# Causal attention scores from float16 pairs, with the row scores in eight tiles of 64 rows by 32 columns

## The chip, the cores and the metric

The kernel runs on one core of one Trainium2 chip. The metric is the time of one execution on the device in microseconds (us). The kernel before takes 319.84 us, the median of three runs (319.51, 319.84 and 322.22).

## What is computed

One transformer layer on `x` of 2 x 512 tokens with 512 features, all in float32:

```
xn   = layernorm(x)
q    = (xn @ wq.T + bq)  as 32 heads of 16;   k, v = xn @ wk.T + bk, xn @ wv.T + bv  (one head of 16 for all)
attn = softmax(causal(q . k / sqrt(16))) . v, heads side by side
out  = x + attn @ wo.T + bo + ffn(xn)
ffn  = down(silu(gate(xn)) * up(xn))
```

`gate`, `up` and `down` are octonion products with ternary weights (each weight becomes -s, 0 or s), 512 to 1360 to 512 features. The scores are an inner product of length 16 between each query head and the one key head.

## The kernel before

**Precision by parts.** A float32 value is carried as a sum of bfloat16 parts. A query has three parts, a key three, and of the nine products the six largest are kept: `PAIRS` lists them as (part of q, part of k). With 16 features each, a score is one matmul over 6 x 16 = 96 rows (`BANDS`). `qstack` holds the query parts band by band and `kstack` the key parts. Two more rows (`ROWS` = 98) carry minus the row maximum of each query as two bfloat16 parts against ones in `kstack`.

**Two passes over the scores.** A group is 4 heads of one batch, so there are 16 groups (`NG`).
- Row scores (`scores_by_row`, L924): queries on the PSUM partitions, keys along the free axis, only to find each row's maximum. A block is 64 queries (`a` = 0 to 7) as two halves of 32 (`odd`), each against keys 0 to 32(2a+odd+1). The output of each of the four heads `h` takes 32 partitions, so the weights are 96 rows by 32 columns and four matmuls stand side by side in the array. Even and odd halves go to two neighbouring PSUM banks. Ahead of each score matmul, L943 puts the causal mask in by a matmul of `pick` and `maskq` (64 or 32 columns). A group has 64 mask and 64 score matmuls, in five units (`UNITS`: blocks 3 and 2; 4 and 1; 6 and 0; 7; 5) and three visits (`VISITS`: unit 0; units 1, 2; units 3, 4). VectorE reduces each block to minus its maxima (`maxima`, L715), `split_maxima` makes two parts, TensorE turns them (`turn_maxima`, L961), `copy_maxima` takes them out, and SyncE stores them to DRAM and loads them into the two extra rows of `qstack` (`load_maxima`, L265).
- Column scores (`scores_by_column`, L964): keys on the partitions, 98 rows by 128 columns, 512 query columns, ten blocks a group, in two PSUM banks in turn. ScalarE takes the exponential of each (`exponent`, L530) with an immediate scale, GpSimd clears the upper corner of diagonal blocks, and `weighted_sums` (L979, L987) multiplies with the values in float32 at 32 columns a head.

**Order of the work.** Every engine's order is written by hand with semaphores.
1. To about 45 us: layer norm, transposes, the float32 projections `project_q` (L819, eight of them) and `project_kv`; VectorE and ScalarE build the ternary matrices. Of each query tile ScalarE makes the first part (`q_first`, L405), VectorE the rest (`q_rest`, L579, eight instructions), later ScalarE the second (`q_second`) and GpSimd the third (`q_third`). SyncE stores the parts to DRAM (`store_high`, `store_low`).
2. From 45 to about 131 us: the hidden layer, `hidden` (L869, L889), 22 steps of 16 matmuls; among them the down weights are turned and the row scores of groups 0 and 1 are done (`EARLY`, `ROWS_AT`). The keys' parts are made from a DRAM round trip: `k_first`, `k_rest`, `k_cast`, `k_stack`.
3. Then 17 steps k = 0 to 16: column scores of group k at places s = 0 to 9, row scores of group k + 2 at three of these places (in steps 0 to 13; for k > 0 unit 0 behind s = 0, units 1 and 2 behind s = 3, units 3 and 4 behind s = 6), the turn of the maxima of group k + 1 behind s = 3 and with it the sums of group k - 1. The down projection (L919) fills the places of steps 0 to 12, two matmuls each, and the output projection (L1003, float32) those of 12 to 16. Column score s waits for the exponential two places before.

SyncE's queue in this stage: in step k it waits for all column scores of group k - 1, issues the six loads of `load_stack(k+3)` (L260), and then waits for the maxima of group k + 1, stores them (L267), waits for the store and loads them (L270). Column score 0 of the next step waits for that load. Early on (about 57 to 69 us) it issues `load_stack` 0 to 3 between the stores.

## Time and profile before

| | |
|---|---|
| profiled execution | 319.63 us, of it a span of 317.8 us |
| TensorE matmuls | busy 307.0 us (97%), 3535 |
| VectorE | busy 205.7 us (65%) |
| ScalarE | busy 163.7 us (52%) |
| GpSimd | busy 101.1 us (32%) |
| chain that ended last | TensorE 79%, VectorE 9%, ScalarE 5%, waiting for nothing shown 4% |
| of it by line | L889 18%, L976 12%, L919 12%, L987 10%, L950 10%, L1003 7%, L943 4% |
| granted TensorE clock | full in all 40 slices |

The profile is of one execution. A matmul's duration in it is longer than the distance between the starts of two that follow each other, as they overlap, so what a row of matmuls costs is read from the difference of two starts and not from a duration. Idle time is put down to the engine whose semaphore came last.

### The profile page before, as it was taken

How to read it: one execution, taken by the hardware profiler on the slowest of the kernel's cores; microseconds unless marked ns; L12 is line 12 of the kernel's file. 1: busy time of each engine (PE TensorE's matmuls, PEld its weight loads, DVE VectorE, ACT ScalarE, POOL GpSimd, SP SyncE). 2: the span in 40 equal slices, each digit the busy share in tenths (PEclk: the TensorE clock that was granted, in tenths of full speed). 3: DMA queues.
4: the chain of work that ended last, by engine and by line, in shares of the span. 5: the costliest groups of instructions: out<-in, count | busy, mean ns of one | idle time of the engine just before them, and what ended most of it. 6: DMA issues, size and time to landing. Idle time of an engine off the chain costs nothing.

```text
span 317.8 us, 8396 instructions
## 1 busy us (share of the span) xinstructions
PE 307.0 (97%) x3535; PEld 143.1 (45%) x3535; DVE 205.7 (65%) x399; ACT 163.7 (52%) x291; POOL 101.1 (32%) x139
## 2 busy tenths in 40 slices
PE   7899999989999999889999999999999999999995
PEld 2545444435544445444444444444444444444441
DVE  3897995775456656676687677866876778741224
ACT  1519938866533333654575457545754574455410
POOL 4110003769444443332233223322332232223120
PEclk9999999999999999999999999999999999999999
DMA  7960112463000000001211111022111210100003
GB/s 251 382 238 19 51 50 83 135 197 101 1 0 2 3 1 3 0 9 52 53 36 28 47 53 48 17 48 53 36 25 50 53 35 21 38 3 35 34 35 132
DMA packets 19110, 19.52 MB, mean 61 GB/s; under 512 B 5632, under 2 KB 15488, under 8 KB 19072
## 3 DMA queue, kind: packets, MB, share of 16 engines
q1 hardware_dynamic: 18240, 18.42, 18.6%
q8 instruction: 28, 0.46, 0.6%
q10 hardware_dynamic: 832, 0.56, 0.5%
q14 instruction: 10, 0.08, 0.1%
HBM read 13.46 MB, written 5.51 MB: 60 GB/s over the span
## 4 chain that ended last, share of the span: by engine, by line
PE 79%; DVE 9%; ACT 5%; issue 4%; DMA 1%; POOL 0%; POOLq 0%; SPq 0%; DVEq 0%
PE ps L889 18%; PE ps L976 12%; PE ps L919 12%; PE ps L987 10%; PE ps L950 10%; PE ps L1003 7%; PE ps L943 4%; PE ps L825 3%; DVE xhl L575 1%; DMA x_sb<-x 1%; DVE early L610 1%; DVE hid L688 1%; DVE mgu L618 1%; DVE gated L682 1%; ACT md L447 1%
## 5 line engine op out<-in xcount | busy, mean ns | idle before, releaser
L715 DVE TENSOR_REDUCE negm<-ps 128x2 f32<-128x512 f32 (+7 forms) x128 | 89.2, 745 | 18.1 <-PE ps L950 17.3
L889 PE MATMUL ps<-xhl,mgu 128*128 128x512 f16 (+1 forms) x352 | 78.4, 379 | 1.7 <-DVE hid L688 1.7
L537 ACT ACTIVATE mgu<-ps 128x512 f32<-128x512 f32 x80 | 47.2, 597 | 39.4 <-PE ps L976 37.3
L537 ACT ACTIVATE early<-ps 128x512 f32<-128x512 f32 x80 | 46.9, 596 | 37.2 <-PE ps L976 35.3
L976 PE MATMUL ps<-raw,kstack 98*128 98x512 bf16 x160 | 60.1, 382 | 1.6 <-DVE mrows L733 0.8
L889 PEld LDWEIGHTS ps<-xhl,mgu 128*128 128x128 f16 (+1 forms) x352 | 34.0, 99 | 41.6 <-DVE hid L688 3.0
L919 PE MATMUL ps<-mdT,hbuf 128*128 128x512 f16 (+1 forms) x176 | 51.9, 379 | 0.0
L950 PE MATMUL ps<-kstack,raw 96*32 96x224 bf16 (+15 forms) x1024 | 40.6, 277 | 0.0
L372 POOL TENSOR_SCALAR_AFFINE_SELECT mgu<-mgu 128x512 f32<-128x512 f32 x32 | 20.4, 637 | 61.5 <-ACT mgu L537 61.4
L372 POOL TENSOR_SCALAR_AFFINE_SELECT early<-early 128x512 f32<-128x512 f32 x32 | 20.4, 637 | 57.9 <-ACT early L537 57.8
L352 POOL TENSOR_TENSOR hbuf<-hid,hbuf 128x512 f16<-128x512 f32 (+1 forms) x22 | 26.3, 1194 | 37.3 <-ACT hbuf L492 37.3
L682 DVE SCALAR_TENSOR_TENSOR gated<-ps,sig 128x512 f32<-128x512 f32 (+1 forms) x22 | 15.2, 690 | 28.8 <-ACT sig L485 28.8
L1003 PE MATMUL ps<-wo_sb,xnT 128*128 128x512 f32 x64 | 31.9, 595 | 0.7 <-DVE xnT L746 0.7
L976 PEld LDWEIGHTS ps<-raw,kstack 98*128 98x128 bf16 x160 | 15.3, 96 | 32.0 <-issue 11.3
L492 ACT ACTIVATE hbuf<-hid 128x512 f16<-128x512 f32 (+1 forms) x22 | 13.8, 629 | 30.6 <-DVE hid L688 30.6
L825 PE MATMUL ps<-xnT,early 128*128 128x512 f32 x64 | 28.2, 595 | 0.0
L919 PEld LDWEIGHTS ps<-mdT,hbuf 128*128 128x128 f16 (+1 forms) x176 | 16.8, 98 | 17.0 <-issue 0.3
L943 PEld LDWEIGHTS ps<-maskq,pick 128*32 128x32 bf16 x1024 | 14.4, 95 | 21.9 <-issue 15.5
L950 PEld LDWEIGHTS ps<-kstack,raw 96*32 96x32 bf16 x1024 | 20.3, 94 | 3.3
L943 PE MATMUL ps<-maskq,pick 128*32 128x64 bf16 (+1 forms) x1024 | 20.6, 187 | 0.0
L485 ACT ACTIVATE sig<-ps,gscale 128x512 f32<-128x512 f32 (+1 forms) x22 | 15.0, 682 | 10.6 <-PE ps L889 10.5
L987 PE MATMUL ps<-mgu,v_sb 128*32 128x512 f32 (+3 forms) x256 | 18.9, 433 | 0.0
(94 smaller groups left out, 284.4 us busy)
## 6 DMA issues: line engine op xcount, KB each, us to landing
raw<-q_parts SPq DMA_DIRECT2D x96, 64.0 KB, 2.3
q_parts<-hbuf SPq DMA_DIRECT2D x8, 256.0 KB, 2.3
out<-x_sb SPq DMA_DIRECT2D x8, 256.0 KB, 2.1
early<-wqT SPq DMA_DIRECT2D x1, 1024.0 KB, 7.6
x_sb<-x SPq DMA_DIRECT2D x2, 512.0 KB, 11.7
wo_sb<-woT SPq DMA_DIRECT2D x1, 1024.0 KB, 15.3
q_parts<-hbuf SPq DMA_DIRECT2D x8, 128.0 KB, 1.7
raw<-wg SPq DMA_DIRECT2D x1, 680.0 KB, 9.3
```

Of the source, the lines that this page charges most:

```text
L352: nc.gpsimd.tensor_tensor(hbuf[0:rows, 1, m, cols], hid[0:rows, b, :], hbuf[0:rows, 0, m, cols], ALU.subtract).then_inc(hlo_ready, 1)
L372: nc.gpsimd.affine_select(out=corner, in_=corner, compare_op=ALU.is_ge, fill=0.0, base=0, pattern=[[0, GH], [1, P]], channel_multiplier=-1 ...
L537: nc.scalar.activation(dst, ps[:, 4 + s % 2, :].rearrange("p (h q) -> p h q", h=GH), ACT.Exp, scale=float(HD) ** -0.5).then_inc(exp_ready, 1)
L715: last = nc.vector.tensor_reduce(negm[:, g % 2, 2 * a:2 * a + 2], ps[:, bank:bank + 2, col:col + keys], axis=AX.X, op=ALU.max, negate=True)
L825: last = nc.tensor.matmul(ps[:, Q_BANK + m, :], wq_sb[:, c, m * P:(m + 1) * P], xnT[:, c, b * T:(b + 1) * T], start=c == 0, stop=c == DC - 1)
L889: last = nc.tensor.matmul(ps[0:rows, bank, :], w[:, c, m * P:m * P + rows], xh[:, c, t], start=c == 0 and h == 0, stop=c == DC - 1 and h == 1)
L919: last = nc.tensor.matmul(ps[:, DOWN_BANK, :], hbuf[0:rows, h, m, tile * P:(tile + 1) * P], mdT[0:rows, m, :], start=m == 0 and h == 0, st ...
L943: nc.tensor.matmul(ps[h * QB:(h + 1) * QB, bank + odd, end - (2 - odd) * QB:end], pick[:], maskq[:, 0:(2 - odd) * QB], start=col == 0, sto ...
L950: last = nc.tensor.matmul(ps[h * QB:(h + 1) * QB, bank + odd, col:col + keys], qstack[0:BANDS, at_q:at_q + QB], kstack[0:BANDS, (g // GB) ...
L976: nc.tensor.matmul(ps[:, 4 + s % 2, :].rearrange("p (h q) -> p h q", h=GH), kstack[:, at_k:at_k + P], qs[:, :, t * P:(t + 1) * P], start=T ...
L987: last = nc.tensor.matmul(ps[h * VW:(h + 1) * VW, SUMS_BANK, kc * P:T], v_sb[:, g // GB * TT + kc, :], probs[g % 2][:, at:at + WIDTH[kc]], ...
L1003: last = nc.tensor.matmul(ps[:, bank, :], attnT[:, c, t * P:(t + 1) * P], wo_sb[:, c, :], start=c == 0, stop=c == DC - 1, skip_group_check ...
```

## The change

Queries and keys are scaled by factors from the norms of the weights, and each is carried as two float16 parts; four products (two by two) replace the six of bfloat16, 64 rows in place of 96. The stack of 64 rows is held twice, on partitions 0 to 63 and 64 to 127 (`COPIES`), and in `scores_by_row` the even halves use the lower and the odd halves the upper copy, with `odd` now the inner loop and `h` the outer. Masks are done in the same halves. Column scores use 66 rows. For the scaling there are new small instructions: squares with a sum on ScalarE, a matmul of the sums with ones (`norm`), a power on GpSimd, and products on VectorE (`kv_scale`). The exponential's scale becomes a tensor operand. `q_rest` is gone from VectorE, `k_cast` from ScalarE, `store_high` from SyncE. The diff without its declarations:

```diff
-PAIRS = [(0, 0), (0, 1), (0, 2), (1, 0), (1, 1), (2, 0)]
+PAIRS = [(0, 0), (0, 1), (1, 0), (1, 1)]
 BANDS = len(PAIRS) * HD
+COPIES = 2
...
-QSLOTS = 2
+QSLOTS = 6
...
+            def store_pair(u):
                 b, m = u // DC, u % DC
-                sp.wait_ge(q1_ready, u + 1)
-                sp.dma_start(q_dram[0, m * P:(m + 1) * P, b * T:(b + 1) * T], qhigh[:, u, :]).then_inc(q_out[u], 16)
-
-            def store_low(u):
-                b, m = u // DC, u % DC
-                sp.wait_ge(q2_ready, u + 1)
-                sp.wait_ge(q3_ready, u + 1)
-                sp.dma_start(q_dram[1:3, m * P:(m + 1) * P, b * T:(b + 1) * T].rearrange("r p t -> p r t"),
-                             qlow[:, u % QSLOTS]).then_inc(q_out[u], 16)
+                sp.wait_ge(qh_ready, u + 1)
+                sp.wait_ge(ql_ready, u + 1)
+                sp.dma_start(q_dram[:, m * P:(m + 1) * P, b * T:(b + 1) * T].rearrange("r p t -> p r t"),
+                             qpair[:, u % QSLOTS]).then_inc(q_out[u], 16)
...
-                sp.wait_ge(q_out[g // 2], 32)
-                for r, (part, _) in enumerate(PAIRS):
+                sp.wait_ge(q_out[g // 2], 16)
+                for r, (part, _) in enumerate(PAIRS * COPIES):
...
-            for r in range(len(PAIRS)):
+            for r in range(COPIES * len(PAIRS)):
...
+            for h in range(COPIES):
+                rows = slice(h * BANDS, h * BANDS + QB)
+                pool.wait_ge(consts, 2 + 2 * h)
+                nc.gpsimd.affine_select(out=pick[rows, :], in_=pick[rows, :], compare_op=ALU.not_equal, fill=1.0, base=0,
+                                        pattern=[[-1, QB]], channel_multiplier=1).then_inc(consts, 1)
+                nc.gpsimd.affine_select(out=maskq[rows, :], in_=maskq[rows, :], compare_op=ALU.is_ge, fill=MASKED, base=0,
+                                        pattern=[[-1, 2 * QB]], channel_multiplier=1).then_inc(consts, 1)
...
+            def part_scale(w):
+                pool.wait_ge(normsb_ready, w + 1)
+                nc.gpsimd.tensor_tensor(qkscale[:, w:w + 1], norms[:, w:w + 1], half[:, 0:1], ALU.pow).then_inc(qkscale_ready, 1)
+
+            pool.wait_ge(consts, 6)
+            rsqrt(TILE_SETS[0])
+            rsqrt(TILE_SETS[1])
+            part_scale(0)
+            pool.wait_ge(qkscale_ready, 1)
+            nc.gpsimd.tensor_tensor(bq_scaled[:], bq_sb[:], qkscale[:, 0:1].to_broadcast([P, DC]), ALU.mult).then_inc(qkscale_ready, 1)
+            rsqrt(TILE_SETS[2])
+            part_scale(1)
...
+            def squares_of(w, src, dst, scale):
+                nc.scalar.activation(dst, src, ACT.Square, scale=scale, accum_out=squares[:, w:w + 1]).then_inc(squares_ready, 1)
+
+            def norm(w):
+                act.wait_ge(norms_ready, w + 1)
+                nc.scalar.activation(norms[:, w:w + 1], ps[:, 6, w:w + 1], ACT.Copy).then_inc(normsb_ready, 1)
+
+            def q_full(u):
                 act.wait_ge(q_ready, u + 1)
-                nc.scalar.activation(qhigh[:, u, :], ps[:, Q_BANK + u % DC, :], ACT.Identity,
-                                     bias=bq_sb[:, u % DC:u % DC + 1]).then_inc(q1_ready, 1)
-
-            def q_second(u):
-                act.wait_ge(qr_ready, u + 1)
+                nc.scalar.activation(qfull[u], ps[:, Q_BANK + u % DC, :], ACT.Identity, scale=qkscale[:, 0:1],
+                                     bias=bq_scaled[:, u % DC:u % DC + 1]).then_inc(qf_ready, 1)
+
+            def q_high(u):
+                act.wait_ge(qf_ready, u + 1)
...
+                act.wait_ge(kvscale_ready, 2)
+                nc.scalar.activation(kvt[:], ps[:, 6, 0:KN], ACT.Identity, scale=kvscale[:, 0:1],
+                                     bias=bkv_scaled[:, 0:1]).then_inc(kf_ready, 1)
+
+            def k_high():
+                act.wait_ge(kfull_ld, 16 * COPIES * len(PAIRS))
                 act.wait_ge(q_ready, B * DC)
-                nc.scalar.activation(kfirst, kfull, ACT.Copy).then_inc(k1_ready, 1)
-
-            def k_cast():
-                act.wait_ge(kr_ready, 1)
-                nc.scalar.activation(kcast, krest, ACT.Copy).then_inc(kc_ready, 1)
...
+            act.wait_ge(small_ld, 16 * 4)
+            act.wait_ge(wq_ld, 16)
+            squares_of(0, wq_sb[:].rearrange("p c n -> p (c n)"), hbuf[:, 0, 1:3, :].rearrange("p m t -> p (m t)"), (2.0 * D) ** 0.5 / TOP)
+            squares_of(1, bq_sb[:], hbuf[:, 0, 3, 0:DC], 2.0 ** 0.5 / TOP)
             x_high(0)
-            act.wait_ge(small_ld, 16 * 4)
-            q_first(0)
-            q_first(1)
-            q_first(2)
+            norm(0)
+            act.wait_ge(qkscale_ready, 2)
+            q_full(0)
+            q_full(1)
+            q_full(2)
...
+            act.wait_ge(wkv_ld, 16)
+            squares_of(2, wkv_sb[:].rearrange("p c n -> p (c n)"), hbuf[:, 0, 1, 0:DC * KV], (2.0 * D) ** 0.5 / TOP)
+            squares_of(3, bkv_sb[:], hbuf[:, 0, 3, 0:1], 2.0 ** 0.5 / TOP)
             act.wait_ge(tern_done, 2)
             for c in BY_ACT[1]:
                 expand(c, 0, mu, range(J))
-                q_first(3 + c)
-            q_first(7)
+                q_full(3 + c)
+            norm(1)
...
-                                     scale=float(HD) ** -0.5).then_inc(exp_ready, 1)
+                                     scale=escale[:, 0:1]).then_inc(exp_ready, 1)
...
-            def q_rest(u):
-                dve.wait_ge(q1_ready, u + 1)
-                nc.vector.scalar_tensor_tensor(out=qrest[u], in0=ps[:, Q_BANK + u % DC, :], scalar=bq_sb[:, u % DC:u % DC + 1],
-                                               in1=qhigh[:, u, :], op0=ALU.add, op1=ALU.subtract).then_inc(qr_ready, 1)
-
-            def k_rest():
-                dve.wait_ge(k1_ready, 1)
-                nc.vector.scalar_tensor_tensor(out=krest, in0=kfirst, scalar=bands_sb[:, 0:1], in1=kfull,
-                                               op0=ALU.mult, op1=ALU.add).then_inc(kr_ready, 1)
+            def k_pairs():
+                dve.wait_ge(kh_ready, 1)
+                nc.vector.scalar_tensor_tensor(out=kpairs[:], in0=khigh, scalar=bands_sb[:, 0:1], in1=kfull,
+                                               op0=ALU.mult, op1=ALU.add).then_inc(kpairs_ready, 1)
 
             def k_stack():
-                dve.wait_ge(kc_ready, 1)
-                nc.vector.scalar_tensor_tensor(out=kstack[0:BANDS, :], in0=kcast, scalar=bands_sb[:, 1:2], in1=krest,
-                                               op0=ALU.mult, op1=ALU.add).then_inc(kstack_ready, 1)
+                dve.wait_ge(kpairs_ready, 1)
+                nc.vector.tensor_copy(kstack[0:BANDS, :], kpairs[0:BANDS, :]).then_inc(kstack_ready, 1)
+
+            def kv_scale():
+                dve.wait_ge(qkscale_ready, 3)
+                nc.vector.scalar_tensor_tensor(out=kvscale[:], in0=qkscale[:, 1:2], scalar=bands_sb[:, 1:2], in1=bands_sb[:, 2:3],
+                                               op0=ALU.mult, op1=ALU.add).then_inc(kvscale_ready, 1)
+                nc.vector.scalar_tensor_tensor(out=back[:], in0=qkscale[:, 0:1], scalar=float(HD) ** 0.5, in1=qkscale[:, 1:2],
+                                               op0=ALU.mult, op1=ALU.mult).then_inc(escale_ready, 1)
+                dve.wait_ge(kvscale_ready, 1)
+                nc.vector.tensor_tensor(bkv_scaled[:], bkv_sb[:], kvscale[:], ALU.mult).then_inc(kvscale_ready, 1)
+                dve.wait_ge(escale_ready, 1)
+                nc.vector.reciprocal(escale[:], back[:]).then_inc(escale_ready, 1)
...
-            q_rest(7)
+            kv_scale()
...
+                nc.vector.tensor_scalar(mparts[:, g % 2, 0, :], flat, 1.0 / MROW, None, ALU.mult).then_inc(m1_ready, 1)
                 dve.wait_ge(m1_ready, g + 1)
-                nc.vector.tensor_tensor(mparts[:, g % 2, 1, :], flat, mparts[:, g % 2, 0, :],
-                                        ALU.subtract).then_inc(mparts_ready, 1)
+                nc.vector.scalar_tensor_tensor(out=mparts[:, g % 2, 1, :], in0=flat, scalar=1.0 / MROW, in1=mparts[:, g % 2, 0, :],
+                                               op0=ALU.mult, op1=ALU.subtract).then_inc(mparts_ready, 1)
...
+            def norm(w):
+                pe.wait_ge(squares_ready, 2 * (w + 1))
+                for i, part in enumerate((squares[:, 2 * w:2 * w + 1], squares[:, 2 * w + 1:2 * w + 2], tiny[:])):
+                    last = nc.tensor.matmul(ps[:, 6, w:w + 1], ones[:], part, start=i == 0, stop=i == 2)
+                last.then_inc(norms_ready, 1)
...
                 project_q(u)
+                if u == 6:
+                    norm(1)
             pe.wait_ge(wkv_ld, 16)
             pe.wait_ge(thr_ready, 2)
+            pe.wait_ge(normsb_ready, 2)
             project_kv()
...
-                    for odd in range(2):
-                        for h in range(GH):
-                            nc.tensor.matmul(ps[h * QB:(h + 1) * QB, bank + odd, end - (2 - odd) * QB:end], pick[:],
-                                             maskq[:, 0:(2 - odd) * QB], start=col == 0, stop=False, skip_group_check=True)
+                    for h in range(GH):
+                        for odd in range(2):
+                            half_rows = slice(odd * BANDS, (odd + 1) * BANDS)
+                            nc.tensor.matmul(ps[h * QB:(h + 1) * QB, bank + odd, end - (2 - odd) * QB:end], pick[half_rows, :],
+                                             maskq[half_rows, 0:(2 - odd) * QB], start=col == 0, stop=False, skip_group_check=True)
                 for a, col in blocks:
-                    for odd in range(2):
-                        keys = QB * (2 * a + odd + 1)
-                        for h in range(GH):
+                    for h in range(GH):
+                        for odd in range(2):
+                            half_rows = slice(odd * BANDS, (odd + 1) * BANDS)
+                            keys = QB * (2 * a + odd + 1)
                             at_q = (g % SLOTS) * GW + h * T + keys - QB
-                            last = nc.tensor.matmul(ps[h * QB:(h + 1) * QB, bank + odd, col:col + keys], qstack[0:BANDS, at_q:at_q + QB],
-                                                    kstack[0:BANDS, (g // GB) * T:(g // GB) * T + keys],
+                            last = nc.tensor.matmul(ps[h * QB:(h + 1) * QB, bank + odd, col:col + keys],
+                                                    qstack[half_rows, at_q:at_q + QB],
+                                                    kpairs[half_rows, (g // GB) * T:(g // GB) * T + keys],
                                                     start=False, stop=True, skip_group_check=True)
                 last.then_inc(rows_ready, 1)
...
+                nc.tensor.transpose(ps[0:2 * NQ, TURN_BANKS[g], 0:P // 2].bitcast(FP16),
+                                    mparts[:, g % 2].rearrange("p a s -> p (a s)"), ident16[:]).then_inc(mt_ready, 1)
...
```

## Rows read from the trace of the kernel before

**Rows 1.** Busy time by stretch: stretch, length, each engine's busy us (instructions), clock.
```profile
51.00:65.00 14.00, 12.29 (x59) 5.41 (x56) 9.50 (x15) 10.01 (x22) 8.30 (x7) 1.00 0.43 126
...
86.00:130.80 44.80, 44.80 (x437) 20.95 (x436) 26.30 (x41) 14.85 (x23) 21.25 (x18) 1.00 0.01 2
...
178.00:209.80 31.80, 31.76 (x562) 14.90 (x557) 23.47 (x43) 17.81 (x30) 9.41 (x15) 1.00 0.16 40
```
**Rows 2.** Timeline of TensorE matmuls in one step: start us, us, instructions.
```profile
192.22 0.38 PE L976 MATMUL ps<-raw,kstack 98*128 98x512 bf16 x1
...
193.48 0.39 PE L976 MATMUL ps<-raw,kstack 98*128 98x512 bf16 x1
...
195.02 0.60 PE L919 MATMUL ps<-mdT,hbuf 128*128 128x512 f16 x2
195.45 0.38 PE L976 MATMUL ps<-raw,kstack 98*128 98x512 bf16 x1
195.76 0.28 PE L943 MATMUL ps<-maskq,pick 128*32 128x64 bf16 x16
195.88 0.53 PE L950 MATMUL ps<-kstack,raw 96*32 96x224 bf16 x16
196.34 0.39 PE L976 MATMUL ps<-raw,kstack 98*128 98x512 bf16 x1
...
197.00 0.81 PE L976 MATMUL ps<-raw,kstack 98*128 98x512 bf16 x2
197.74 0.28 PE L943 MATMUL ps<-maskq,pick 128*32 128x64 bf16 x16
...
198.21 0.28 PE L943 MATMUL ps<-maskq,pick 128*32 128x64 bf16 x16
...
198.75 0.22 PE L961 MATMUL ps<-identb,mparts 128*32 128x128 bf16 x1
```
**Rows 3.** Groups of instructions by line and shape: busy, mean ns, idle before, releasers.
```profile
L537 ACT ACTIVATE mgu<-ps 128x512 f32<-128x512 f32 x80 | 47.2, 597 | 39.4 <-PE ps L976 37.3
...
L485 ACT ACTIVATE sig<-ps,gscale 128x512 f32<-128x512 f32 x20 | 13.6, 682 | 8.8 <-PE ps L889 8.8
```
**Rows 4.** Waits over the whole span: who waited for whom, us, times, longest.
```profile
PEld ps L976 <- ACT early L537: 6.1, 13, 1.1
...
PEld ps L976 <- ACT mgu L537: 4.2, 12, 0.5
```
**Rows 5.** Timelines of TensorE, ScalarE, VectorE and GpSimd in the first 50 us.
```profile
16.53 0.28 PE L853 MATMUL ps<-wsum,ones 128*128 128x2 f32 x2
...
23.82 0.69 ACT L407 ACTIVATE hbuf<-ps,bq_sb 128x512 bf16<-128x512 f32 x1 [2.75 <-PE ps L825]
...
26.79 1.33 ACT L442 ACTIVATE md<-raw 128x1360 f16<-128x1360 f32 x1
...
45.58 0.47 ACT L418 ACTIVATE kvt<-ps,bkv_sb 128x256 f32<-128x256 f32 x1 [1.21 <-PE ps L832]
47.12 2.73 ACT L447 ACTIVATE md<-early,signs_sb 128x170 f16<-128x170 f16 x8 [1.06 <-DVE early L610]
...
36.63 0.75 DVE L581 SCALAR_TENSOR_TENSOR hbuf<-ps,bq_sb,hbuf 128x512 f32<-128x512 f32 x1
...
17.94 1.01 POOL L335 TENSOR_TENSOR rstd<-vare,half 128x4 f32<-128x4 f32 x1 [8.36 <-DVE vare L560]
```
**Rows 6.** Timeline of SyncE's queue about one step: issue start us, us.
```profile
184.84 3.82 SPq L260 DMA_DIRECT2D raw<-q_parts  x6
189.11 0.30 SPq L267 DMA_DIRECT2D minus_maxima<-mrows  x1
190.63 0.23 SPq L270 DMA_DIRECT2D raw<-minus_maxima  x1
```
**Rows 7.** DMA issues of the page: count, KB each, median us to landing.
```profile
raw<-q_parts SPq DMA_DIRECT2D x96, 64.0 KB, 2.3
```

More of the change, by code:

```diff
@@ L142, in build @@
         rest_words = ends[0].bitcast(FP32)
[L143 to L145 removed]
+        qfull = [rest_words[:, u * T:(u + 1) * T] for u in range(6)] + [xn[:, u, :] for u in range(2)]
+        qpair = ends[1][:, 0:2 * QSLOTS * T].rearrange("p (s r t) -> p s r t", s=QSLOTS, r=2)
         kvt = sb("kvt", [P, KN])
[L147 to L151 removed]
+        kfull = early[:, 2 * D:2 * D + TOK]
+        khigh = early[:, TT * D:TT * D + TOK // 2].bitcast(FP16)
+        kpairs = sb("kpairs", [P, TOK], FP16)
+        kstack = sb("kstack", [ROWS, TOK], FP16)
         v_sb = sb("v_sb", [P, NT, VW])
@@ L162, in build @@
         spare = sb("spare", [P, 1])
+        squares = sb("squares", [P, 4])
+        tiny = sb("tiny", [P, 1])
+        norms = sb("norms", [P, 2])
+        qkscale = sb("qkscale", [P, 2])
+        bq_scaled = sb("bq_scaled", [P, DC])
+        kvscale = sb("kvscale", [P, 1])
+        bkv_scaled = sb("bkv_scaled", [P, 1])
+        back = sb("back", [P, 1])
+        escale = sb("escale", [P, 1])
         rstd = sb("rstd", [P, NT])
@@ L253, in _ @@
             sp.dma_start(bo_sb[:], bo.rearrange("(a n) -> a n", a=1).to_broadcast([P, D])).then_inc(bo_ld, 16)
-            for u in range(B * DC):
-                store_high(u)
             def load_stack(g):
-                sp.wait_ge(q_out[g // 2], 32)
-                for r, (part, _) in enumerate(PAIRS):
+                sp.wait_ge(q_out[g // 2], 16)
+                for r, (part, _) in enumerate(PAIRS * COPIES):
                     sp.dma_start(
@@ L316, in _ @@
         def _(pool):
-            for m in (identf, ident16, identb, pick, maskq):
+            for m in (identf, ident16, pick, maskq):
                 nc.gpsimd.memset(m[:], 0.0).then_inc(filled, 1)
+            nc.gpsimd.memset(tiny[:], TINY).then_inc(filled, 1)
             nc.gpsimd.memset(ones[:], 1.0).then_inc(filled, 1)
@@ L475, in _ @@
                 expand(c, 0, mu, range(J))
-                q_first(3 + c)
-            q_first(7)
+                q_full(3 + c)
+            norm(1)
+            q_full(7)
             kv_full()
@@ L672, in _ @@
             x_low(1)
-            q_rest(6)
             negatives(2)
             ternary(2)
-            q_rest(7)
+            kv_scale()
             expand(DOWN_FIRST[0], 1, md)
@@ L851, in _ @@
             project_q(0)
+            norm(0)
             pe.wait_ge(wsum_ready, 2)
@@ L1080 @@
                 signs[rows, 1, c, k] = s[i ^ k, k, i]
-    bands = np.zeros((BANDS, 2), np.float32)
-    for r, (_, part) in enumerate(PAIRS):
-        bands[r * HD:(r + 1) * HD, 0:part] = -1.0
+    bands = np.zeros((P, 3), np.float32)
+    for r, (_, part) in enumerate(PAIRS * COPIES):
+        bands[r * HD:(r + 1) * HD, 0] = -float(part)
+    bands[:, 1] = np.tile(np.repeat([1.0, 0.0], HD), KT)
+    bands[:, 2] = 1.0 - bands[:, 1]
     arrays = {
```

135 lines of the change are left out of this document (55 added, 80 removed).

## The prediction

> **What bounds the kernel now.** I read the busy time by stretch first. TensorE is busy in all of 86 to 130.8 us and in 31.76 of the 31.80 us of three column-score steps, while VectorE has 23.47 and ScalarE 17.81 us of work there [rows 1]. So from 65 us to about 301 us the time is what TensorE issues, and an instruction less on it is time less, as long as the two other engines keep up. Only 51 to 65 us shows holes, 14.00 less 12.29 = 1.7 us [rows 1]. Then I read one step on TensorE by its starts, since the durations overlap [rows 2]. What the reader should see:
> - Two down matmuls of 512 columns start at 195.02 and the next kind at 195.45: 0.215 us for 512 columns, 2.38 columns a ns. They are float16 and the one behind them is bfloat16, with no gap: the type by itself costs nothing.
> - Visit 0: the column score at 195.45 occupies the array until 195.665, the first mask starts at 195.76, a gap of 0.095. Sixteen masks take 0.12 us, 7.5 ns each. From 195.88 to 196.34 are 16 score matmuls. Each of the four array columns takes 224, 256, 160 and 192 keys, 832 in all, which is 0.35 us; 0.11 is left behind the last.
> - Units 1 and 2: 197.74 to 198.21 is 0.47 = 0.12 of masks + 0.35 for 832 columns; 198.21 to 198.75 is 0.54 = 0.12 + 0.40 for 960 columns and 0.02. The turn of the maxima at 198.75 follows without the 0.1 us gap.
> - Units 3 and 4: 192.22 to 193.48 less 0.215 is 1.045 = 0.095 + 0.12 + 0.726 for 1728 columns + 0.11.
>
> So the row scores are bound by the columns streamed, four side by side, and only the masks go at an issue pace.
>
> **Row scores.** A block has, per head, 32(2a+1) and 32(2a+2) columns, one after the other now; summed over the eight blocks 4352 columns, 1.83 us a group. If the two halves of rows work at the same time, the longer one sets the time: 64(a+1) per block, 2304 columns, 0.97 us. The saving is 0.86 us a group. Eight pairs of load and matmul at 7.5 ns are 0.06 us a block, under the stream from a = 2 on and 0.03 us above it for a = 0, but that block shares a unit of 0.215 us, so I take nothing for it. The last of eight tiles starts seven places (0.053 us) behind the first where it was three (0.022), 0.03 us a visit, 0.09 a group. Left: 0.77 us a group, and 16 groups give **12.3 us**.
>
> The masks go from 7.5 ns to something between 3.7 (bound by their streams, which halve) and 7.5 (issue). I take 7.5; the other end is 64 x 3.8 ns x 16 = 3.9 us more gain.
>
> **The turn behind visit (1, 2).** The rows show a gap of about 0.1 us where tiles of 32 columns follow or precede whole-array matmuls, and none between row scores and the turn, whose tile has 128 rows as theirs had [rows 2]. Now the tile has 64 rows and the turn still 128 x 32. Nothing here shows a switch between those two; it costs between 0 and the 0.1 us of the nearest rows. I take 0.1, as it is a change of the shape of the tile too: 15 turns, **-1.5 us**. The Trainium skill, TensorEngine Tiling (Array Packing), section Tiling Modes, states that changing the tiling mode drains the engine; by that rule the 1.5 us are lost, without it the sum would be 1.5 us lower.
>
> **Exponential.** Its scale becomes a tensor operand. ScalarE's exponential with an immediate takes 597 ns, the sigmoid of the same shape with a tensor scale 682 [rows 3], so +85 ns. ScalarE has room (17.8 of 31.8 us, 30 x 0.085 = 2.6 more), but column score s waits for exponential s - 2. Where a down matmul pair lies between, places are 0.65 us apart and the loop of 0.43 to the start, 0.68 and 0.05 is under two of them. Where nothing lies between, as in the two scores from 197.00 (0.81 instead of 0.60) [rows 2], the delay is paid. TensorE's weight loads waited on ScalarE 13 + 12 times [rows 4]: at most 25 x 0.085 = 2.1 us, at least 0. About ten of these have only column scores on both sides: **-0.9 us**.
>
> **The start.** Projections are TensorE's until about 45 us. Two norms of three one-column float32 matmuls stand in it, by the pair at 16.53 (0.14 us) [rows 5] 0.07 each, together +0.4 us. On ScalarE the sum of squares over 2048 columns is new, about 2.0 us by the 1360 columns in 1.33 [rows 5], then small ones; it lies ahead of `q_full(0)`, and ScalarE waits 2.75 us for the third projection before 23.82 [rows 5], so that is hidden. GpSimd's two tiny operations (1.01 us for one of 4 elements [rows 5]) stand before the third `rsqrt` and delay VectorE's normalisation by about 1.5 us; the 8 x 0.66 us of `q_rest` that go from VectorE cover it (two of them, 1.3 us, are directly behind). If the cover were gone it would cost those 1.5 us. On VectorE four more `q_rest` (2.6 us, as the one at 36.63 [rows 5]) leave before the third ternary matrix, on which ScalarE waited 1.06 us at 47.12 [rows 5]. `kv_scale` adds some 0.5 us there, still ahead of ScalarE, which is then released by `project_kv` alone: its copy at 45.58 moves to 45.98, ends 0.47 later, and the expansion starts at 46.45 instead of 47.12. The chain from there to 65 us is ScalarE and VectorE in turn, so this is **+0.7 us** of gain. Bounds: the 1.7 us of holes above, and 1.5 us of loss if the new chain of norm, power and scale comes late or a function table has to be loaded more often. The squares of the key weights, 0.8 us between expansions on ScalarE, are ahead of the same wait.
>
> **What is moved on the queues.** `store_high` leaves SyncE; with it `load_stack` and the keys' round trip get eight loads instead of six, early ones with some 20 us to spare. `k_cast` (ScalarE) and a slower form of `k_stack` go, in a stretch where TensorE is full: nothing. In a step the stack's six issues take up to 3.82 us, from 184.84, and the store of the maxima waits behind them, at 189.11 [rows 6]. Eight take 5.1 us, to 189.93, while the maxima would be ready by about 188.75: the store is 1.2 us late. The load issued at 190.63 lands, with the 2.3 us of the stack's loads as a bound [rows 7], by 192.9; column score 0 is at 195.45 [rows 2]. Of this slack of about 2.5 us, 1.2 go to the queue and 0.3 to the shorter visit (3, 4). About 1 us is left, so nothing on the path; this is the cover to watch. VectorE has 23.5 us of work in what becomes 29.8 us.
>
> **Sum.** 12.3 - 1.5 - 0.9 + 0.7 = 10.6 us. The profiled execution takes 319.63 us, 0.2 below the median of the runs, of which 1.83 lie outside its span. 319.63 - 10.6 = **309.0 us**, a span of 307.2.
>
> **Rivals.**
> - **The halves overlap in part.** The two row halves of one strip share loads or the way out, and half of the 12.3 us comes. For it: a load stands ahead of every matmul, and the trace of before has no row tile at all. Against: the loads hide today behind the streams (units at exactly the columns' time). It gives 319.6 - 6.2 + 1.7 = 315. In the Trainium skill, TensorE: Matmul & The Clock Gate, section Part 3: Packing small matmuls, four row tiles give 3.07 times the rate of one, a loss of that kind; by three quarters of the gain the sum would be 312. No run so far shows it. Chance 0.13.
> - **The halves do not overlap, slower.** Place: the score matmuls of L950 with `odd` as inner loop. If one strip of columns takes one matmul at a time and starts go in order, each head's odd half waits for its even half and blocks the next head: four even halves in a row, 128(2a+1) columns a block, 8192 a group against 4352. That is 1.6 us a group more, 26 us: 346 us. It decides as soon as two halves of one strip cannot run together. Against: four strips run together with starts 7.5 ns apart. Chance 0.04; another 0.02 for a slower run by the start.
> - **The store of the maxima becomes the wait.** If the issues go slower with eight (single ones are uneven) or the store's landing is held up by the stack's transfers, column score 0 waits 1 us in half of 12 steps: 315 us. Chance 0.06.
> - **Nothing to gain**, with ScalarE or VectorE taking up what TensorE gives: their loads per step speak against it. Within 1%: 0.05.
> - **More.** Masks and switches free of cost and all of the holes filled: 12.3 + 3.9 + 1.7 = 17.9, near 302. It is the low end of my own case.
>
> My forecast, all between 303 and 313, has 0.70. The predicted 309.0 is its middle estimate. The range 303 to 315 holds this and the two rivals at 315 in part. One per cent, 3.2 us, is what a measurement tells from no change: faster 0.87 (forecast, half-way and queue cases), within it 0.07, slower 0.06.
>
> **What will show it.** Unit 0 should take about 0.12 + 0.19 + 0.05 us and a step about 9.9 instead of 10.6; visit (3, 4) 0.31 us less, visit (1, 2) 0.23, visit 0 0.13. A gap of 0.1 us should stand ahead of the turn. The exponential should read about 682 ns. The first sigmoid should be 0.7 us earlier. The store of the maxima should follow the stack's loads directly, and column score 0 should have no wait on it. I am wrong if a unit's length still follows the sum of both halves, if the masks spread, or if TensorE waits at place 0.

## The result

The changed kernel takes **308.25 us**, the median of four executions (307.09 to 309.35); the kernel before took 319.67 beside it. The ratio is 0.9625 with a 95% interval of 0.959 to 0.966. Forecast were 309.0 us, 303 to 315, and faster with a chance of 0.87. The profiled execution of the changed kernel took 309.35 us, 307.6 of it span, and was the slowest of the four. The reason for that is a section of its own below: in some executions of either kernel TensorE is at half clock for a few microseconds, and this is one of them.

### The profile after

First the busy time by stretch; columns are stretch, length, busy us of TensorE, its weight loads, VectorE, ScalarE and GpSimd with instructions, granted clock, DMA share and GB/s.

```profile
51.00:65.00 14.00, 13.21 (x64) 5.94 (x61) 9.49 (x15) 10.01 (x22) 8.29 (x7) 1.00 0.49 136
65.00:86.00 21.00, 21.00 (x130) 10.86 (x131) 11.25 (x22) 12.67 (x23) 13.87 (x12) 1.00 0.43 129
86.00:128.00 42.00, 42.00 (x433) 19.20 (x432) 24.98 (x40) 14.85 (x23) 20.09 (x17) 1.00 0.01 2
128.00:132.00 4.00, 3.29 (x16) 1.46 (x13) 2.95 (x6) 3.04 (x5) 1.15 (x1) 1.00 0.00 0
...
146.00:178.00 32.00, 31.87 (x594) 14.08 (x587) 25.29 (x47) 20.29 (x31) 9.38 (x15) 1.00 0.23 61
```

TensorE is still full from 65 us on, so the bound has not moved, and ScalarE has become busier in a step. Up to 65 us 0.8 us of holes are left of 1.7 [rows 1]. From 130 us on there are further ones, which the kernel before has too (section 5). Then one step, the timeline of TensorE's matmuls (start us, us, instructions), to be read against [rows 2]:

```profile
188.39 0.38 PE L1019 MATMUL ps<-raw,kstack 66*128 66x512 f16 x1
188.70 0.22 PE L983 MATMUL ps<-maskq,pick 64*32 64x64 bf16 x8
...
189.25 0.39 PE L1019 MATMUL ps<-raw,kstack 66*128 66x512 f16 x1
...
191.22 0.38 PE L1019 MATMUL ps<-raw,kstack 66*128 66x512 f16 x1
191.53 0.25 PE L983 MATMUL ps<-maskq,pick 64*32 64x64 bf16 x16
191.59 0.37 PE L991 MATMUL ps<-kpairs,raw 64*32 64x224 f16 x16
191.90 0.39 PE L1019 MATMUL ps<-raw,kstack 66*128 66x512 f16 x1
...
193.39 0.25 PE L983 MATMUL ps<-maskq,pick 64*32 64x64 bf16 x16
193.46 0.37 PE L991 MATMUL ps<-kpairs,raw 64*32 64x288 f16 x16
193.62 0.31 PE L983 MATMUL ps<-maskq,pick 64*32 64x64 bf16 x16
193.77 0.45 PE L991 MATMUL ps<-kpairs,raw 64*32 64x416 f16 x16
194.15 0.23 PE L1003 MATMUL ps<-ident,mparts 128*32 128x128 f16 x1
```

Visit 0, between two column scores, is 191.22 to 191.90 = 0.68 us where it was 0.89; visit (3, 4) is 0.86 where it was 1.26; visit (1, 2), from its first mask to the turn, 0.76 where it was 1.01. Together 0.86 us a step, where 0.13, 0.31 and 0.23 were forecast, 0.67 together. The turn at 194.15 now has a gap ahead: unit 2's scores start at 193.77 and stream 0.215 us (512 columns on the busiest tile), spread included until about 194.04.

The same places in both kernels make the account (spans; the changed kernel's profiled execution):

| from | to | before | after | difference |
|---|---|---|---|---|
| start | hidden step at 65 us | 64.99 | 65.00 | 0.0 |
| there | first column score | 67.38 | 65.45 | -1.9 |
| there | turn of step 0 | 2.78 | 3.06 | +0.3 |
| turn of step 0 | turn of step 1 | 10.88 | 11.95 | +1.1 |
| turn of step 1 | turn of step 13 (12 steps) | 127.01 | 117.38 | -9.6 |
| turn of step 13 | turn of step 14 | 9.99 | 9.94 | 0.0 |
| there | end | 34.77 | 34.82 | 0.0 |

The gain lies in the row scores, as expected; the 1.9 us of the second row are the row scores of groups 0 and 1. Four things were not: the start gives nothing, step 0 loses, step 13 gives nothing, and a step gives 0.80 us instead of 0.67.

### The profile page after: what moved, and what is told of

Same layout as the page of the kernel before. It is cut to its first block, busy times and chain, and to the rows that moved or that the text cites. A ratio compares the mean times of both kernels' runs of the same rounds, so it can differ in the third digit from the quotient of the medians.

```text
span 307.6 us, 8451 instructions
## 1 busy us (share of the span) xinstructions
PE 296.9 (97%) x3547; PEld 134.6 (44%) x3547; DVE 199.1 (65%) x395; ACT 177.4 (58%) x300; POOL 102.6 (33%) x143
## 4 chain that ended last, share of the span: by engine, by line
PE 83%; ACT 6%; DVE 5%; issue 3%; DMA 1%; POOL 0%; POOLq 0%; SPq 0%; DVEq 0%
PE ps L929 19%; PE ps L958 12%; PE ps L1019 12%; PE ps L1030 11%; PE ps L856 9%; PE ps L1046 7%; PE ps L991 6%; PE ps L983 3%; ACT mgu L570 1%; DMA x_sb<-x 1%; ACT early L570 1%; PE ps L848 1%; DVE hid L720 1%; DVE gated L714 1%; PE ps L944 1%
## 5 line engine op out<-in xcount | busy, mean ns | idle before, releaser
L570 ACT ACTIVATE early<-ps,escale 128x512 f32<-128x512 f32 x80 | 52.9, 686 | 28.8 <-PE ps L1019 28.7
L570 ACT ACTIVATE mgu<-ps,escale 128x512 f32<-128x512 f32 x80 | 53.2, 687 | 28.1 <-PE ps L1019 28.0
L1019 PE MATMUL ps<-raw,kstack 66*128 66x512 f16 x160 | 61.0, 389 | 1.7 <-ACT early L570 0.7
L958 PE MATMUL ps<-mdT,hbuf 128*128 128x512 f16 (+1 forms) x176 | 53.2, 387 | 0.0
L1019 PEld LDWEIGHTS ps<-raw,kstack 66*128 66x128 f16 x160 | 15.5, 97 | 34.8 <-issue 13.7
L991 PE MATMUL ps<-kpairs,raw 64*32 64x128 f16 (+15 forms) x1024 | 28.2, 283 | 0.0
L983 PE MATMUL ps<-maskq,pick 64*32 64x64 bf16 (+1 forms) x1024 | 19.7, 190 | 0.0
L720 DVE TENSOR_TENSOR hid<-ps,gated 128x512 f32<-128x512 f32 (+1 forms) x22 | 15.2, 690 | 6.1 <-PE ps L929 5.9
L1030 PE MATMUL ps<-early,v_sb 128*32 128x512 f32 (+3 forms) x256 | 19.0, 435 | 0.0
## 6 DMA issues: line engine op xcount, KB each, us to landing
wo_sb<-woT SPq DMA_DIRECT2D x1, 1024.0 KB, 15.5
```

Of the source, the lines that this page charges most:

```text
L570: nc.scalar.activation(dst, ps[:, 4 + s % 2, :].rearrange("p (h q) -> p h q", h=GH), ACT.Exp, scale=escale[:, 0:1]).then_inc(exp_ready, 1)
L958: last = nc.tensor.matmul(ps[:, DOWN_BANK, :], hbuf[0:rows, h, m, tile * P:(tile + 1) * P], mdT[0:rows, m, :], start=m == 0 and h == 0, st ...
L983: nc.tensor.matmul(ps[h * QB:(h + 1) * QB, bank + odd, end - (2 - odd) * QB:end], pick[half_rows, :], maskq[half_rows, 0:(2 - odd) * QB], ...
L991: last = nc.tensor.matmul(ps[h * QB:(h + 1) * QB, bank + odd, col:col + keys], qstack[half_rows, at_q:at_q + QB], kpairs[half_rows, (g // ...
L1019: nc.tensor.matmul(ps[:, 4 + s % 2, :].rearrange("p (h q) -> p h q", h=GH), kstack[:, at_k:at_k + P], qs[:, :, t * P:(t + 1) * P], start=T ...
L1030: last = nc.tensor.matmul(ps[h * VW:(h + 1) * VW, SUMS_BANK, kc * P:T], v_sb[:, g // GB * TT + kc, :], probs[g % 2][:, at:at + WIDTH[kc]], ...
```

## Experiments

Each set of experiments had its own executions of the kernel before, so its median differs a little from one experiment to the next; it is given beside each.

### 1. Do the two row halves work at once?

The whole of the changed kernel, but both halves on the lower copy of the stack.

```diff
-half_rows = slice(odd * BANDS, (odd + 1) * BANDS)
+half_rows = slice(0, BANDS)          # masks and scores
-for h in range(GH):
-    for odd in range(2):
+for odd in range(2):
+    for h in range(GH):
```

> The changed kernel, but both halves of a block use the lower copy of the stack (rows 0 to 63), with the even or odd half as the outer loop as in the kernel before. Only the working of two row halves at once is taken away; loads, parts, scaling and the exponential stay. Theory (the gain is the overlap of the two row halves): the row scores go back to 4352 streamed columns a group, 0.86 us a group more, 16 groups 13.8 us, less the shorter spread of starts 1.4 us, and 2 to 3 us more if the masks go back to 7.5 ns each: 320 to 324 us. Rival (the gain comes from 64 rows in place of 96, from float16 or from the order): the time stays within 2 us of the changed kernel's 308.3.

It ran at 324.83, 328.13 and 330.56 us, and its profiled execution took 1597 us, with every kind of matmul stretched from the start on and a granted clock shown as full. Nothing in its program explains that one; it is left open. So it was run again.

> The first experiment again, since its runs lay 6 us apart and its profiled one took 1597 us, far from all others. Theory as there: 320 to 324 us; from the streamed columns with the masks counted in (masks 768 and scores 4352 a group instead of 512 and 2304, at 2.38 columns a ns) 0.97 us a group, 15.5 us: 323.7. Rival: within 2 us of 308.3.

Measured: 324.74, 324.87, 326.09 and 329.74 us (before 319.64), ratio 1.017 [1.014, 1.020]. Its timeline of TensorE, visit 0 and the end of visit (1, 2):

```profile
201.08 0.28 PE L983 MATMUL ps<-maskq,pick 64*32 64x64 bf16 x16
201.20 0.53 PE L991 MATMUL ps<-kpairs,raw 64*32 64x224 f16 x16
201.66 0.39 PE L1019 MATMUL ps<-raw,kstack 66*128 66x512 f16 x1
...
203.74 0.59 PE L991 MATMUL ps<-kpairs,raw 64*32 64x416 f16 x16
204.25 0.23 PE L1003 MATMUL ps<-ident,mparts 128*32 128x128 f16 x1
```

The visit has its old length back, 0.58 us from the first mask, with 64 rows, float16, two copies loaded and everything else as in the changed kernel. Gone is that two halves stream together; the order of the loops differs too, and experiment 2 shows that it is worth nothing. The three visits of a step are 0.41, 0.21 and 0.34 us longer than in the changed kernel, 0.96 together, where 0.97 were expected from the columns. From the turn of step 1 to that of step 13 it takes 150.86 to 279.43, 128.57 us, 0.93 a step more. Compared at the same granted clock (0.989 over the span in both) it is 324.8 against 309.35 us. So **the overlap of the row halves is worth about 15 us: 15.5 by these single executions, 14.9 by sixteen times 0.93**. Without it the change would be a loss, by about 2.4 us at that same clock (the kernel before has 322.0 to 322.7 there). That is the price of the other edits. Its medians lie further apart, 325.48 against 319.64, because none of its executions but the unexplained one had a mean clock above 0.989.

The masks tell why a step gains more than forecast. With serial halves sixteen masks take 0.12 us again (201.08 to 201.20), with two halves 0.07 (191.53 to 191.59). As many masks are issued in either, so the 7.5 ns of the kernel before were not an issue pace. They depend on how many tiles share the masks: the busiest tile has 192 mask columns in the one case (0.08 us) and 128 in the other (0.05).

### 2. Is it the order of the loops?

The loops as in the diff above, the row halves as in the changed kernel.

> The changed kernel with the even or odd half as the outer loop and the head as the inner one, for masks and scores: four tiles of the lower rows, then four of the upper. Theory: eight different tiles follow each other in either order, so the streams of a unit are the same: within 1 us of the changed kernel, 308.3. Rival (the alternation of row halves is what lets the masks go at 4.4 ns each instead of 7.5): the first masks of a visit take 0.12 us instead of 0.07, 48 visits and 32 second units: 2.4 to 4 us slower, 311 to 312.

308.16 us (306.70 to 310.20, before 320.88): the same. The first masks of visit 0 take 0.07 us as in the changed kernel:

```profile
189.04 0.24 PE L983 MATMUL ps<-maskq,pick 64*32 64x64 bf16 x16
189.11 0.37 PE L991 MATMUL ps<-kpairs,raw 64*32 64x224 f16 x16
```

And the other way round, on the kernel before:

> The kernel before with its two inner loops of the row scores exchanged: the head is the outer loop and the even or odd half the inner one, so that two matmuls in a row go to the same 32 columns of the array. Theory (a strip takes one matmul at a time and matmuls start in their order): four halves in a row per block, 8192 columns a group instead of 4352, 26 us more, and the masks some 6 us more: about 345 to 352 us. It is the price of the rival of the prediction in which the row halves don't overlap. Rival (a matmul for a free strip may pass one that waits): about 320 us.

320.32 us against 320.88, ratio 1.0006 [0.997, 1.004], where 26 us or more were expected. The medians mix executions at different clocks. At full clock it is a loss of about 0.6 us: five of its six executions took 320.2 to 320.4, those of the kernel before 319.3 to 319.9. The timeline of this kernel:

```profile
195.74 0.29 PE L943 MATMUL ps<-maskq,pick 128*32 128x64 bf16 x16
195.87 0.54 PE L950 MATMUL ps<-kstack,raw 96*32 96x224 bf16 x16
196.34 0.39 PE L976 MATMUL ps<-raw,kstack 98*128 98x512 bf16 x1
```

Visit 0 is 0.60 us instead of 0.58 [rows 2]. So the mechanism of the prediction's slower rival does not exist in this form: a matmul that finds its strip taken does not keep the next ones, for other strips, from streaming. What counts is the sum of columns per tile, and their order hardly. Experiment 1 did not bear on this, as the halves were the outer loop there.

### 3. The exponential's tensor operand

```diff
-scale=escale[:, 0:1]).then_inc(exp_ready, 1)
+scale=2.0 ** -20).then_inc(exp_ready, 1)
```

> The changed kernel with an immediate constant as the scale of the exponential (the weights that come out are others; nothing else differs). Theory: the tensor operand costs 85 to 90 ns on each of 160 exponentials, and some 10 to 20 of them are on TensorE's path: 0.9 to 1.8 us faster, 306.5 to 307.4, with the exponential at about 598 ns; the stretch from the turn of the maxima in step 13 to that in step 14, which shrank by 0.05 us only, shrinks by about 0.3 us more. Rival (the exponential is covered everywhere): no difference.

306.49 us (306.43 to 308.78). Groups by line and shape, of the changed kernel and then of this one:

```profile
L570 ACT ACTIVATE early<-ps,escale 128x512 f32<-128x512 f32 x80 | 52.9, 686 | 28.8 <-PE ps L1019 28.7
```

```profile
L570 ACT ACTIVATE early<-ps 128x512 f32<-128x512 f32 x80 | 46.9, 596 | 32.7 <-PE ps L1019 30.4
```

The operand costs 90 ns each. At full clock the changed kernel's one execution took 307.09 and the three of this one 306.43 to 306.47: 0.65 us in all. By stretches it is more. The twelve steps shrink from 117.38 to 117.14 (144.60 to 261.74), the way from the turn of step 13 to that of step 14 from 9.94 to 9.61, and the way from the first column score to the turn of step 0 from 3.06 to 2.78 (130.98 to 133.76), exactly the 2.78 of the kernel before: 0.85 together. The way from the turn of step 0 to that of step 1 cannot be compared, as the granted clock differs there. TensorE's weight loads waited for exponentials 25 times in the kernel before [rows 4], 54 times in the changed kernel and 18 times here, so the number of waits was not the fixed quantity that the prediction took it for. The largest part, 0.33 us, is paid in step 13, where only output projections lie between column scores and several scores stand side by side. There the waits for ScalarE had no room, and the 0.40 us that visit (3, 4) gave were taken up: 0.33 by the operand.

### 4. The norms at the start

```diff
-for i, part in enumerate((squares[:, 2 * w:2 * w + 1], squares[:, 2 * w + 1:2 * w + 2], tiny[:])):
-    last = nc.tensor.matmul(ps[:, 6, w:w + 1], ones[:], part, start=i == 0, stop=i == 2)
+for i, part in enumerate((squares[:, 2 * w:2 * w + 1],)):
+    last = nc.tensor.matmul(ps[:, 6, w:w + 1], ones[:], part, start=True, stop=True)
```

> The changed kernel with one float32 matmul of a single column in each of the two norms instead of three (the biases and the tiny constant are left out of the norm; the factors change a little, and the exponential's scale with them). Theory: six half passes took TensorE from 16.20 to 16.79 us and again from 40.48 to 41.07, 0.59 us each instead of the 0.2 that was predicted; each stands ahead of the projections that release ScalarE's first sigmoid. One matmul of two passes takes about 0.2: the first sigmoid comes 0.8 us earlier and the kernel is 0.7 us faster in median, 307.5. Rival (the stretch up to 65 us is held by another chain, of ScalarE and VectorE): no difference at 65 us.

307.27 us (306.26 to 307.58), 1.0 below the changed kernel's median, and 306.26 and 306.31 against 307.09 at full clock. First the changed kernel's timelines of TensorE and ScalarE:

```profile
16.20 0.50 PE L863 MATMUL ps<-squares,ones 128*128 128x1 f32 x4
16.56 0.36 PE L863 MATMUL ps<-tiny,ones 128*128 128x1 f32 x2
16.79 0.36 PE L891 MATMUL ps<-wsum,ones 128*128 128x2 f32 x2
...
46.68 0.56 ACT L447 ACTIVATE kvt<-ps,bkv_scaled,kvscale 128x256 f32<-128x256 f32 x1 [1.12 <-PE ps L869]
47.15 2.71 ACT L473 ACTIVATE md<-early,signs_sb 128x170 f16<-128x170 f16 x8
49.87 1.28 ACT L520 ACT_TABLE_LOAD   x1
51.17 0.69 ACT L520 ACTIVATE sig<-ps,gscale 128x512 f32<-128x512 f32 x1
```

and then this kernel's:

```profile
16.32 0.28 PE L863 MATMUL ps<-squares,ones 128*128 128x1 f32 x2
16.46 0.36 PE L891 MATMUL ps<-wsum,ones 128*128 128x2 f32 x2
...
45.91 0.56 ACT L447 ACTIVATE kvt<-ps,bkv_scaled,kvscale 128x256 f32<-128x256 f32 x1 [1.12 <-PE ps L869]
```

A float32 matmul counts as two in these rows (x2), called two passes here. Three of a single column are six passes and take 0.59 us (16.20 to 16.79), not 0.2. The first of them alone takes 0.14 (16.32 to 16.46 in the second rows); each one directly behind another of its kind takes about 0.22. The chain of norm, projections, ScalarE's copy and first sigmoid follows: two norms shorter by 0.45 us each, in an execution whose projections began 0.12 us later, let ScalarE's copy start 0.77 us earlier, and TensorE goes on at 64.23 instead of 65.00. VectorE, relieved of `q_rest`, is no longer what ScalarE waits for there (`kv_scale` is done at 45.4), just as forecast.

### 5. The half clock in step 0

The page of the changed kernel shows a granted clock of 0.7 and 0.8 in two of its 40 slices. By windows, the changed kernel:

```profile
132.00:134.00 2.00, 1.05 (x35) 0.38 (x34) 1.29 (x3) 1.94 (x4) 1.07 (x1) 0.96 0.04 8
134.00:136.00 2.00, 1.88 (x66) 0.98 (x67) 0.66 (x1) 0.69 (x1) 1.18 (x3) 0.50 0.04 4
136.00:138.00 2.00, 2.00 (x6) 0.61 (x4) 1.69 (x4) 0.69 (x1) 0.13 (x1) 0.50 0.03 8
138.00:140.00 2.00, 2.00 (x36) 0.60 (x35) 0.39 (x1) 1.26 (x2) 0.10 (x1) 0.50 0.00 0
140.00:142.00 2.00, 2.00 (x9) 0.75 (x7) 1.93 (x4) 0.92 (x2) 0.53 (x1) 0.83 0.00 0
```

In that stretch the clock is 1.2 GHz instead of 2.4. Ahead of it TensorE has holes, by its timeline:

```profile
131.75 0.39 PE L1019 MATMUL ps<-raw,kstack 66*128 66x512 f16 x1 [0.70 <-ACT early L570]
...
133.51 0.22 PE L1003 MATMUL ps<-ident,mparts 128*32 128x128 f16 x1 [0.67 <-ACT early L570]
134.12 0.59 PE L1019 MATMUL ps<-raw,kstack 66*128 66x512 f16 x1 [0.40 <-DVE mrows L765]
```

The kernel before has such holes too, in an execution at full clock:

```profile
133.58 0.39 PE L976 MATMUL ps<-raw,kstack 98*128 98x512 bf16 x1 [0.61 <-ACT early L537]
...
135.15 0.22 PE L961 MATMUL ps<-identb,mparts 128*32 128x128 bf16 x1 [0.28 <-ACT early L537]
136.12 0.38 PE L976 MATMUL ps<-raw,kstack 98*128 98x512 bf16 x1 [0.75 <-DVE mrows L733]
```

They are the wait for ScalarE's function table and first exponentials, and for the first maxima. The executions of either kernel fall into three classes by their mean clock. For the changed kernel a mean of 1.000 goes with 307.1 us, 0.994 with about 308.3 and 0.989 with about 309.4. For the kernel before 1.000 goes with 319.3 to 319.9, 0.995 with 320.9 to 321.4 and 0.989 with 322.0 to 322.7. In the profiled execution the way from the turn of step 0 to that of step 1 took 11.95 us; in experiment 2's profiled one, at full clock, 9.40 (133.60 to 143.00). The half clock costs 2.5 us there. The holes were then filled:

```diff
+def fill(n):
+    for _ in range(n):
+        nc.tensor.matmul(ps[:, SUMS_BANK, :], mdT[:, 0, 0:P], mdT[:, 0, :], start=True, stop=True)
+# step 0: fill(3) before column score 2, fill(3) before the turn, fill(1) before column score 4
```

> The changed kernel with seven matmuls of 512 float16 columns, whose output nobody reads, in the three holes of TensorE in step 0 (3 before column score 2, 3 before the turn of the maxima, 1 before column score 4). Theory: the holes there are followed by a stretch at half clock in some executions, 134 to 141 us in the profiled one, which costs about 2.4 us; filled, the granted clock stays full: all runs near 307.0 with a spread below 0.5 us, span 305.2 to 305.6. Rival (the clock falls for another reason, or the fill itself delays the chain): the spread of 307 to 310 stays, or all runs are 0.5 us longer than the best ones.

307.08 us, all five between 306.80 and 307.64, clock 0.998 to 1.000. The window after the holes, in this kernel:

```profile
134.00:136.00 2.00, 1.93 (x70) 1.04 (x70) 1.03 (x3) 0.73 (x2) 1.39 (x3) 1.00 0.04 4
```

The same edit on the kernel before, with two matmuls at the second place:

> The kernel before with six matmuls of 512 float16 columns, whose output nobody reads, in the holes of step 0. Its own executions lie between 319.3 and 322.6 us. Theory: the upper ones have the same half-clock stretch behind the holes as the changed kernel has; filled, all lie within 0.6 us, at 319.3 to 320, and the granted clock is full. Rival (the spread has another cause): it stays.

319.50 us, twelve executions from 319.33 to 319.74, where the seventeen of the kernel before beside it ran from 319.36 to 322.34, six of them above 320.8. So the upper classes of both kernels come from these holes; what is left is a spread of 0.8 and 0.4 us. For the kernel before this rests on the times and mean clocks, as no execution of it below full clock was profiled. The two fillings also set right how much the change is worth: filled against filled it is 319.50 to 307.08, 12.4 us.

### 6. Eight loads on SyncE's queue

```diff
-for r, (part, _) in enumerate(PAIRS * COPIES):
+for r, (part, _) in enumerate(PAIRS * (COPIES if g < 4 else 1)):
-pe.wait_ge(stack_ld[g % 2], 16 * COPIES * len(PAIRS) * (g // 2 + 1))
+pe.wait_ge(stack_ld[g % 2], 16 * len(PAIRS) * (2 * min(g // 2 + 1, 2) + max(g // 2 - 1, 0)))
```

> The changed kernel with four loads of the query stack instead of eight for groups 4 to 15: the upper copy, which the odd halves read, is left as it was four groups earlier, so their maxima are of other queries. Theory: eight loads make the store of the maxima land in 2.6 to 3.4 us where it took 1.4 to 2.2 in the kernel before, and TensorE waits for it 0.5 us in all: with four, the load of the maxima is issued 1 us or more earlier and the kernel is 0.3 to 0.5 us faster, 307.8 by medians of 308.2. Rival (the queue is a hidden bound of the steps): 2 us or more faster. Second rival (covered): no difference.

307.29 us (306.91 to 309.31), 306.9 to 307.3 at full clock against 307.1. SyncE's queue in the changed kernel and then in this one:

```profile
181.45 4.79 SPq L265 DMA_DIRECT2D raw<-q_parts  x8
186.29 0.42 SPq L272 DMA_DIRECT2D minus_maxima<-mrows  x1
189.45 0.23 SPq L275 DMA_DIRECT2D raw<-minus_maxima  x1
```

```profile
179.48 2.69 SPq L265 DMA_DIRECT2D raw<-q_parts  x4
183.29 0.30 SPq L272 DMA_DIRECT2D minus_maxima<-mrows  x1
184.69 0.23 SPq L275 DMA_DIRECT2D raw<-minus_maxima  x1
```

With eight the store follows the last stack load at once, and here 3.2 us pass from its issue to that of the load, instead of 1.4; over all such stores it is 1.8 to 3.6 us with eight loads and 1.4 to 2.6 with four. So the load of the maxima is issued at 189.45, and column score 0 stands at 191.22, 1.8 us later. TensorE's weight loads waited for it 0.5 us in two places of the whole trace, and with four loads not at all; yet the twelve steps take 117.33 us (143.48 to 260.81) against 117.38. It is covered, with nothing left in those two places.

### 7. Both repairs

> Both edits: one matmul in each norm, and the holes of step 0 filled. If the two work in different stretches they add: 306.3 us, about 2 us or 0.6% below the changed kernel's median. If one hides the other: 307.

**306.22 us** (306.07 to 306.25), ratio 0.9575 [0.955, 0.960] to the kernel before: the fastest version run, 2.0 us below the changed kernel's median. The factors cancel in the exponential's scale, so for these inputs leaving the biases and the tiny constant out of the norm changes no result but the rounding. It does leave out what bounds the scaled values when biases are large, and the factor when weights are zero. One norm gives 0.8, the filled holes the rest, and they add.

## Why the prediction came out as it did, step by step

- **Row scores, 12.3 us.** The mechanism was right and the size too small. Scores and masks are streams alike; counted together they are 5120 columns a group before and 2816 after, 0.97 us apart, 15.5 us for 16 groups, and experiment 1 measures 14.9 to 15.5. Two terms were mis-sized. The masks were taken at an issue pace of 7.5 ns with nothing to gain, and by their columns (768 to 512 a group) they gained 1.7 us; the bound given (3.9 us) held it. The later start of the last of eight tiles was to cost 0.09 us a group, 1.4 us, and the three visits together show none of it. The reading to be corrected is [rows 2]: 16 masks in 0.12 us on four strips, each with 192 columns, are 0.08 us of stream and 0.04 that stays unexplained, not an issue pace.
- **Turn, -1.5 us.** Right. Experiment 1 has the old row scores and the new turn. Its visit (1, 2) is 1.10 us to the turn where the kernel before has 1.01, and a step takes 10.71 us against 10.58: 0.13, of which 0.02 are the exponential's operand by experiment 3. That leaves 0.11 us for the switch from tiles of 64 rows to one of 128, 15 times 1.6 us. The trace agrees with the rule of the Trainium skill, TensorEngine Tiling (Array Packing), section Tiling Modes, that the engine drains at a change of mode; a switch of the rows alone was enough here.
- **Exponential, -0.9 us.** Right in size: 0.65 us by whole executions, 0.85 by stretches. The places were other ones: 0.33 in step 13 and 0.28 before the turn of step 0, and only 0.24 in the twelve steps between.
- **Start, +0.7 us.** Wrong, measured 0.0. The term that failed is "by the pair at 16.53 (0.14 us) [rows 5] 0.07 each": the pair in that row is one float32 matmul in two passes, so six matmuls are twelve passes. They took 1.2 us in place of 0.4, in part because one directly behind another takes 0.22 and not 0.14. The rest of that step (squares and power hidden, VectorE no longer the wait, `project_kv` the release) is what the trace shows. GpSimd's third `rsqrt` was hardly late, at 18.02 us against 17.94 [rows 5], where 1.5 us were expected: the power of one element took 0.55 us and was done at 17.76, while VectorE's input for the `rsqrt` came at 17.88.
- **Queues.** Right in that nothing was lost, but the cover was thinner than the 1 us that was said: the time from the store to the load grew as well as the store's lateness, and in two places the load came up to 0.3 us late.
- **Rivals.** Partial overlap: excluded, the units stream at the full 2.38 columns a ns per tile. The Trainium skill's 3.07 of four (TensorE: Matmul & The Clock Gate, Part 3: Packing small matmuls) was weighed as a sign of such a loss; for two row halves of 64 the measurement shows none. The serial halves: their price is about 15 us and not 26, since order hardly matters (experiment 2), and they would have ended at 325, still slower. Maxima's store: covered.
- **What the sum left out.** Nothing in it stood for the half clock in step 0; the profiled execution of before was at full clock throughout. It adds 0 to 2.5 us to single executions of either kernel.

The sum of the measured terms is 14.9 to 15.5, less 1.6 for the turn and 0.65 to 0.85 for the exponential, with 0.0 at the start: 12.5 to 13.2 us, against 12.4 us between the filled kernels. Up to 0.8 us is so not placed. One place is step 13, where visit (3, 4) gave 0.40 us and the stretch between the turns shrank by 0.05. The forecast of 309.0 came near the 308.25 partly by luck, because errors stood against each other: 2.6 to 3.2 us more from the row scores, but 0.7 less at the start and about 1.1 lost to the clock in the median execution.

## What to carry to other kernels

Small-tile matmuls cost the columns that stream through the busiest tile, masks included; add these up per tile before taking a short row of starts for an issue limit. Splitting the contraction into two row halves doubled that rate here, with nothing lost, and paid 0.1 us wherever a tile of another height followed. Tiny float32 matmuls ahead of a chain are not free, here 0.14 us for a lone one and 0.22 for each directly behind. And three holes of some tenths of a microsecond were followed, in some executions, by a stretch at half clock: look at the clock of single executions before comparing medians.

## What the runs showed of the hardware

- Eight tiles of 64 rows by 32 columns, in two PSUM banks, stream together at 2.38 columns a ns each (experiment 1: 0.96 us a step lost without it, 0.97 by the columns); masks of neighbouring tiles started 4.4 ns apart (16 in 0.07 us).
- Two matmuls in a row for the same strip hardly hold up the others: exchanging the loops cost about 0.6 us at full clock (320.2 to 320.4 against 319.3 to 319.9), where a full hold-up would be 26.
- A switch between tiles of 64 and of 128 rows, both 32 columns wide, costs 0.11 us.
- A one-column float32 matmul takes 0.14 us, and 0.22 directly behind another; a tensor operand as the scale adds 90 ns to an exponential of 128x512 (596 to 686 ns).
- After holes of 0.70, 0.67 and 0.40 us within 3 us, TensorE was at 1.2 GHz from 134 to about 141 us in the profiled execution; another of the same program had a mean clock of 1.000. With the holes filled, the mean clock was 0.998 or more in all 21 executions of three kernels.
- One execution of 1597 us, with the granted clock shown as full and matmuls of all kinds stretched, remains unexplained.
